# New slot tables for the work carried beside the attention, and the output copies moved from ScalarE to VectorE

### Which function is being tuned?

```python
h = take(projection, x)                                  # (4, 1024, 256)
q, k, v = split(layernorm(h) @ W_qkv + b_qkv)
sim = -(q_row_2 - 2 * q @ k.T + k_col_2) / denom         # per head; norms of q, k and x
h = h + softmax(sim) @ v @ W_proj + b_proj
g = gelu(bitlinear(layernorm(h), W1, b1))                # exact gelu
h = h + bitlinear(g, W2, b2)
# bitlinear: weights round(W / mean|W|) in -1..1; rows x * 127 / max|x| rounded; matmul; scales; bias
```

### Which lines change?

The tables that put each item in a slot are replaced by four explicit ones (`FULL`, `FULL_2`, `FIRST`, `LAST`); an item's place in its slot's list is its place in the order of every engine. The copy of a finished output half goes from ScalarE, where it followed the exponentials of the slot that ends the half, to VectorE one slot later, ahead of that slot's items; the inversion of the softmax sums stands behind the items of its slot instead of ahead of them. The second half of `diag` becomes an item of its own, and `up` waits for the `gq` that reads the same buffer.

```diff
-R_ITEMS = preparation(xT=(0, 0, 1, 1), q=((2, 3), (4, 5), (6, 7), (16, 17)),
-                      k=((18, 19), (22, 23), 27, 27), v=(46, 46, (47, 48), (49, 50)),
-                      xsum=2, sq=(6, 18), sk=(24, 28), absq=20, diag=28, qrow=(29, 30), stat=(37, 41),
-                      fold=42, split=(44, 45, 52, 55), stage=52)
-F_ITEMS = feed_forwards(proj=(8, 9, 10, 11, 12, 13, 14, 15), rstd=16,
-                        xq=(17, 18, 20, 21, 26, 32, 36, 40), xqT=(19, 20, 21, 24, 31, 34, 38, 42),
-                        up=(20, 21, 24, 25, 33, 36, 40, 44),
-                        gelu=((range(0, 4), 26), (range(4, 8), 45)),
-                        gq=(28, 31, 34, 38, 47, 50, 53, 56), gT=(31, 34, 38, 42, 51, 54, 57, 60),
-                        down=(32, 35, 39, 43, 52, 55, 58, 61), store=62)
...
+FULL = {
+    0: [("xT", 0)], 1: [("xT", 1)], 3: [("xT", 2)], 4: [("xT", 3)], 5: [("qa", 0), ("q", 0)],
+    6: [("ka", 0), ("k", 0)], 7: [("proj", 0)], 8: [("proj", 1)], 9: [("proj", 2)],
+    10: [("proj", 3), ("proj", 4)], 11: [("proj", 5), ("proj", 6)], 12: [("proj", 7)],
+    13: [("qa", 1), ("rstd", 0), ("load", 0), ("xq", 0)], 14: [("q", 1)], 15: [("qa", 2), ("xq", 1)],
+    16: [("q", 2), ("xqT", 0), ("xq", 2)], 17: [("up", 0)], 18: [("xqT", 1)], 20: [("xq", 3), ("xqT", 2)],
+    21: [("xq", 4), ("up", 1)], 22: [("xqT", 3), ("up", 2)], 23: [("up", 3), ("xq", 5)],
+    24: [("gelu", range(0, 4)), ("k", 1), ("qa", 3), ("q", 3)], 25: [("gq", 0), ("k", 2), ("k", 3)],
+    29: [("sk", 1), ("sq", 0)], 30: [("sk", 0), ("gq", 1), ("sq", 1)], 31: [("xqT", 4), ("diag", 0)],
+    32: [("gT", 0)], 33: [("gq", 2), ("down", 0)], 34: [("gT", 1)], 35: [("down", 1), ("gq", 3)],
+    36: [("stat", 0)], 37: [("absq", 0), ("xsum", 0), ("v", 0)],
+    38: [("xqT", 5), ("xq", 6), ("qrow", 0), ("xq", 7)], 39: [("qrow", 1)], 40: [("gT", 2)], 41: [("up", 4)],
+    42: [("up", 5)], 43: [("gT", 3), ("base", 0)], 44: [("diag", 1), ("down", 2), ("xqT", 6)], 45: [("up", 6)],
+    46: [("xqT", 7), ("stat", 1), ("down", 3), ("up", 7), ("gelu", range(4, 8))],
+    47: [("gq", 4), ("v", 1), ("fold", 0), ("v", 2)], 48: [("split", ("k", 0)), ("gq", 5), ("split", ("q", 0))],
+    49: [("split", ("k", 1)), ("gT", 4), ("stage", 0), ("gather", 0)], 52: [("gq", 6)],
+    54: [("gT", 5), ("gq", 7)], 55: [("va", 3)], 56: [("v", 3)], 57: [("down", 4), ("stats", 1)],
+    58: [("gT", 6)], 59: [("split", ("q", 1)), ("down", 5)], 60: [("gT", 7)], 62: [("norm", 1)],
+    63: [("down", 6), ("down", 7), ("store", 0)],
+}
...
+FULL_2 = {s: [it for it in its if it[0] not in ("gather", "stats", "norm")] for s, its in FULL.items()}
...
+FIRST = {
+    0: [("stats", 0), ("norm", 0), ("xT", 0), ("xT", 1)], 2: [("wload", 0)], 6: [("xT", 2)], 7: [("xT", 3)],
+    8: [("qa", 0)], 9: [("gather", 0), ("q", 0)], 10: [("qa", 1)], 11: [("q", 1)], 12: [("qa", 2)],
+    13: [("q", 2)], 14: [("qa", 3)], 15: [("q", 3)], 16: [("ka", 0)], 17: [("k", 0), ("load", 0)],
+    18: [("ka", 1), ("stats", 1)], 19: [("k", 1)], 20: [("absq", 0), ("sq", 0), ("ka", 2), ("k", 2)],
+    21: [("xsum", 0), ("ka", 3)], 22: [("k", 3)], 23: [("qrow", 0)], 24: [("qrow", 1), ("sq", 1)],
+    25: [("norm", 1)], 28: [("base", 0), ("wabs", 0)], 29: [("sk", 0)], 30: [("sk", 1)], 32: [("diag", 0)],
+    33: [("stat", 0)], 34: [("wsum", 0)], 35: [("diag", 1)], 39: [("wsum", 1)],
+    40: [("stat", 1), ("fold", 0), ("split", ("k", 0))], 41: [("va", 0)], 42: [("v", 0)], 43: [("tern", 0)],
+    47: [("split", ("q", 0)), ("tern", 1)], 48: [("stage", 0)], 49: [("va", 1)], 50: [("v", 1)],
+    51: [("wT", 0)], 52: [("wT", 1)], 53: [("split", ("k", 1)), ("wT", 2)], 54: [("va", 2)],
+    55: [("split", ("q", 1)), ("v", 2)], 56: [("wT", 3)], 57: [("va", 3)], 58: [("v", 3)],
+}
...
+LAST = {
+    9: [("proj", 0)], 10: [("proj", 1)], 11: [("proj", 2)], 12: [("proj", 3)], 13: [("proj", 4)],
+    14: [("proj", 5)], 15: [("proj", 6)], 16: [("proj", 7)],
+    22: [("rstd", 0), ("load", 0), ("xq", 0), ("xq", 1)], 23: [("xqT", 0), ("xqT", 1)],
+    24: [("xq", 2), ("up", 0)], 25: [("up", 1), ("xq", 3)], 26: [("xqT", 2)], 27: [("xq", 4)], 28: [("xqT", 3)],
+    29: [("up", 2), ("up", 3), ("xqT", 4), ("gelu", range(0, 4))],
+    30: [("gq", 0), ("up", 4), ("gq", 1), ("gT", 0)], 31: [("xq", 5)], 32: [("gT", 1)],
+    33: [("down", 0), ("gq", 2)], 34: [("xqT", 5)], 36: [("xq", 6)], 38: [("gq", 3)], 40: [("up", 5)],
+    41: [("xqT", 6)], 45: [("xq", 7)], 46: [("base", 0)], 49: [("xqT", 7)],
+    50: [("gT", 2), ("up", 6), ("up", 7), ("down", 1), ("gT", 3), ("gelu", range(4, 8))],
+    51: [("down", 2), ("down", 3)], 53: [("gq", 4), ("gq", 5)], 54: [("gT", 4), ("gq", 6)], 55: [("gT", 5)],
+    56: [("down", 4), ("gq", 7)], 57: [("gT", 6)], 58: [("down", 5)], 59: [("gT", 7)], 60: [("down", 6)],
+    61: [("down", 7)], 62: [("store", 0)],
+}
...
+                  ("diag", 1, 2),
...
+ROUNDS = {-1: plan(PRE_ITEMS), 0: plan(FIRST), 1: plan(FULL), 2: plan(FULL_2), 3: plan(LAST), 4: plan(TAIL_ITEMS)}
...
-                if s % NT == 0:
-                    if s > 0:
-                        take_o(b, s // NT - 1)
-                    elif b > 0:
-                        take_o(b - 1, OGS - 1)
                 carried()
 
-            def take_o(b, og):
-                act.wait_ge(pv_done, (b * OGS + og + 1) * NT)
-                half, before = og % HALVES, b * NG + og // HALVES
-                if half == 0 and before > 0:
-                    act.wait_ge(attn_in, before * 16 * GH)
-                    act.wait_ge(sums_in, before * 16)
-                nc.scalar.copy(o_sb[:, half * HALF:(half + 1) * HALF], o_ps[:, og % 2, :]).then_inc(o_read, 1)
-
-            run(setup, items_of, slot, lambda: take_o(B - 1, OGS - 1), act)
+            def close():
+                pass
+
+            run(setup, items_of, slot, close, act)
 
         @block.sync
         def _(sp):
...
                     step.wait()
-                    for c in range(4):
+                    if arg == 1:
+                        dve.wait_ge(unit_free, base + first[("qrow", 1)] + 1)
+                    for c in range(4 * arg, 4 * arg + 4):
                         last = V.tensor_scalar(diag[:, c, :], ident[:], stat[:, c:c + 1], None, ALU.mult)
                     last.then_inc(diag_ready, 1)
                 elif name == "qrow":
                     r = 64 * arg
                     V.tensor_reduce(stat[r:r + 64, 7:8], bank[r:r + 64, :], AX.X, ALU.max)\
                         .then_inc(unit_free, 1)
-                    if arg == 1:
-                        dve.wait_ge(unit_free, base + first[it] + 1)
-                        step.wait()
-                        for c in range(4, 8):
-                            last = V.tensor_scalar(diag[:, c, :], ident[:], stat[:, c:c + 1], None, ALU.mult)
-                        last.then_inc(diag_ready, 1)
                 elif name == "stat":
                     by_head = [bank[:, c * D:(c + 1) * D].rearrange("p (h d) -> p h d", d=HD) for c in range(2)]
                     if arg == 0:
@@ -1110,6 +1086,8 @@
...
                 elif name == "up":
                     step.wait()
+                    if beta * NT + t >= 4:
+                        dve.wait_ge(gq_ready, beta * NT + t - 3)
                     for c in range(2):
                         u = base + first[it] + c
                         dve.wait_ge(unit_full, u + 1)
@@ -1179,15 +1157,29 @@
                     pass_wait(dve, passed_dve)
                     dve_wide["now"] = dve.value_load(wide[0:1, 0:1], min_val=0, max_val=1)
                     row_maxima(b, 0)
-                elif s % GROUP == 2 and g > 0:
+                if s % NT == 1:
+                    if s > 1:
+                        take_o(b, s // NT - 1)
+                    elif b > 0:
+                        take_o(b - 1, OGS - 1)
+                carried()
+                if s % GROUP == 2 and g > 0:
                     invert(b, g - 1)
                 if s == 2 and b > 0:
                     invert(b - 1, NG - 1)
-                carried()
                 if s % GROUP == GROUP - 1 and g + 1 < NG:
                     row_maxima(b, g + 1)
 
+            def take_o(b, og):
+                dve.wait_ge(pv_done, (b * OGS + og + 1) * NT)
+                half, before = og % HALVES, b * NG + og // HALVES
+                if half == 0 and before > 0:
+                    dve.wait_ge(attn_in, before * 16 * GH)
+                    dve.wait_ge(sums_in, before * 16)
+                V.tensor_copy(o_sb[:, half * HALF:(half + 1) * HALF], o_ps[:, og % 2, :]).then_inc(o_read, 1)
+
             def close():
+                take_o(B - 1, OGS - 1)
                 invert(B - 1, NG - 1)
 
             run(setup, items_of, slot, close, dve)
```

More of the change, by code:

```diff
@@ L43, in table @@
 def table(*rows):
-    items = {s: [] for s in range(SLOTS)}
+    items = {}
     for name, arg, s in rows:
-        items[s].append((name, arg))
+        items.setdefault(s, []).append((name, arg))
     return items
```

(23 more changed lines are left out.)

### What does the profiler show before the change?

One profiled execution on the slowest core, in us unless ns is written; L12 is line 12 of the kernel. 1 busy time (PEld: TensorE's weight loads), 2 busy tenths in 40 slices (PEclk: granted clock), 3 DMA queues, 4 the chain that ended last, 5 costly groups with the idle time before them and its releaser, 6 DMA issues.

```text
span 925.7 us, 11807 instructions
## 1 busy us (share of the span) xinstructions
PE 722.7 (78%) x4308; PEld 265.3 (29%) x4308; DVE 485.7 (52%) x1091; ACT 571.5 (62%) x602; POOL 167.4 (18%) x156
## 2 busy tenths in 40 slices
PE   0750699999799989859999889589999777984464
PEld 0320222233233323223333223133242222323122
DVE  5684024355425767765343769637036374413895
ACT  0000578777687777656877687378878858780222
POOL 4320031052021200700011103500102034001110
PEclk9995699999899999979999999799999798997666
DMA  4106946085735341822870705336646045111001
GB/s 131 45 11 154 223 116 102 14 128 193 134 67 99 55 60 21 140 87 52 191 132 5 111 1 94 73 104 118 170 65 110 5 75 86 26 46 24 1 0 46
DMA packets 31874, 76.78 MB, mean 83 GB/s; under 512 B 12608, under 2 KB 14272, under 8 KB 31296
## 3 DMA queue, kind: packets, MB, share of 16 engines
q1 hardware_dynamic: 27648, 66.50, 36.2%
q0 software_dynamic: 3072, 8.39, 3.8%
q10 hardware_dynamic: 1088, 1.05, 0.4%
HBM read 49.69 MB, written 21.76 MB: 77 GB/s over the span
## 4 chain that ended last, share of the span: by engine, by line
PE 46%; DVE 17%; ACT 14%; issue 5%; DMA 5%; POOL 4%; SPq 2%; DVEq 0%; ACTq 0%; POOLq 0%
PE o_ps L511 17%; PE s_ps L561 13%; ACT probs L616 11%; PE m_ps L436 4%; PE m_ps L467 3%; PE m_ps L497 2%; DVE hid L1116 2%; ACT hid L602 2%; POOL h L774 2%; DVE sg L1074 2%; PE m_ps L445 2%; PE m_ps L482 1%; DMA parts_dram<-work 1%; DMA qh<-parts_dram 1%; DVE hid L1078 1%
## 5 line engine op out<-in xcount | busy, mean ns | idle before, releaser
L616 ACT ACTIVATE probs<-s_ps 128x1024 f32<-128x1024 f32 x512 | 492.4, 1026 | 231.0 <-PE s_ps L561 230.9
L511 PE MATMUL o_ps<-probs,vs 128*32 128x512 f32 x2048 | 280.8, 621 | 0.6 <-ACT probs L616 0.6
L561 PE MATMUL s_ps<-qh,kh 64*128 64x512 f32 x1024 | 212.8, 474 | 80.9 <-ACT probs L616 42.4
L561 PEld LDWEIGHTS s_ps<-qh,kh 64*128 64x128 f32 x1024 | 85.5, 190 | 242.6 <-ACT probs L616 186.0
L436 PE MATMUL m_ps<-xT,wqkv 128*128 128x512 f32 x128 | 66.7, 628 | 1.3 <-DVE xT L949 0.8
L511 PEld LDWEIGHTS o_ps<-probs,vs 128*32 128x32 f32 x2048 | 40.8, 109 | 86.9 <-issue 85.4
L960 DVE TENSOR_SCALAR qk<-m_ps,bqk 128x512 f32<-128x512 f32 x32 | 23.8, 749 | 75.0 <-PE m_ps L436 75.0
L822 POOL TENSOR_TENSOR h<-h,b_row 128x256 f32<-128x256 f32 x32 | 25.5, 796 | 193.0 <-DVE xq L1079 193.0
L497 PE MATMUL m_ps<-w2T,gqT 128*128 128x256 bf16 x256 | 37.8, 296 | 26.9 <-DVE gqT L1126 22.9
L602 ACT ACTIVATE hid<-hid 128x1024 f32<-128x1024 f32 x32 | 31.8, 1047 | 42.5 <-DVE hid L1116 42.5
L1116 DVE SCALAR_TENSOR_TENSOR hid<-m_ps,sx,b_row 128x512 f32<-128x512 f32 x64 | 45.2, 745 | 21.4 <-PE m_ps L482 21.3
(11 more groups left out here) (116 smaller groups left out, 667.7 us busy)
## 6 DMA issues: line engine op xcount, KB each, us to landing
parts_dram<-work SPq DMA_DIRECT2D x32, 512.0 KB
qh<-parts_dram SPq DMA_DIRECT2D x96, 128.0 KB
kh<-parts_dram SPq DMA_DIRECT2D x32, 256.0 KB
kh<-parts_dram SPq DMA_DIRECT2D x32, 128.0 KB
attn<-o_sb SPq DMA_DIRECT2D x64, 64.0 KB
a_div<-inv_dram SPq DMA_DIRECT2D x64, 64.0 KB, 2.3
out_h<-h SPq DMA_DIRECT2D x4, 1024.0 KB, 6.9
kh<-parts_dram SPq DMA_DIRECT2D x32, 112.0 KB
```

Source lines behind the costliest of these rows:

```text
L511: last = nc.tensor.matmul(o_ps[32 * hh:32 * hh + 32, og % 2, :], vs[og // HALVES % 2][:, j, hh, :], probs[:, s % 2, hh, :], start=(j == 0) ...
L561: last = nc.tensor.matmul(s_ps[:, n % 2, a, :], kh[g % 2][r, p, j * P:(j + 1) * P], qh[g % 2][r, p, half * HALF:(half + 1) * HALF], start= ...
L616: nc.scalar.activation(probs[:, s % 2, 2 * p:2 * p + 2, :], s_ps[:, n % 2, :, :], ACT.Exp).then_inc(exp_done, 1)
```

### What were the times without the change?

| | us |
|---|---|
| median of 3 executions | 931.71 (930.18 to 932.64) |
| the profiled execution | 927.41, span 925.7 |
| TensorE busy (matmul) | 722.7, 78% of the span |
| ScalarE busy | 571.5, 62% |
| VectorE busy | 485.7, 52% |
| GpSimd busy | 167.4, 18% |
| first output copy starts; last output copy starts | 120.48; 831.73 |
| the copy, 32 times | 0.594 each (median) |

### What happened to the run time?

The edit saved 4.2% of the run time.

The changed kernel takes 890.08 us (median; 887.26 to 893.92), against 930.94 us for the kernel before, in the runs behind this comparison: a ratio of 0.9577, 95% interval 0.9513 to 0.9641. The profiled execution took 887.26 us, its span 885.5 us, 40.2 us less than before.

A forecast was written before the change was run, and what follows sets the result against it. TensorE sets the pace where a slot carries a product, VectorE's item order where a product waits for its bank. 14 + 4 + 3 = 21 us off 931.7 gives 911 us, 8 in 10 between 888 and 937.

The forecast's parts named there:

- 14 us from the second and third rounds: Second and third rounds: the new tables give back 7 us a round, 14 in all.
- 4 from the copies: Output-half copies moved off ScalarE: they count only in slots without a carried product, 4 us for all 32.
- 3 from the first and fourth rounds: First round and fourth round (173.20 us, 147.55 of matmul): may give 3 us between them.
- The second and third rounds wait for VectorE's fold, which waits for GpSimd.: Second round: VectorE's fold starts after 4.20 us waiting for GpSimd, its first instruction takes 5.07, and TensorE's transposed tile waits behind.
- those 14 us: Waits in one eight-slot stretch of the second round, 14.0 of about 23 us; the tables should return most, also in the third.
- the crowding: From slot 47 on, fold, three splits, four gq and inversion crowd VectorE, taking back half and leaving 7 us a round.

### Why was the prediction right in direction and short in size?

The forecast was 911 us, 21 less than before, as a sum of 14 us from the second and third rounds, 4 from the copies and 3 from the first and fourth rounds; measured are 890.08 us. That this lies in the stated range of 888 to 937 us is owed to the width of the range: no step of the sum has the 19.2 us that the fourth round gained.

The main cause is the tables, and not the copies. With the new tables and the copies left on ScalarE the kernel took 886.57 us, 0.9524 of before; with the copies moved and the tables left it took 936.04 us, 1.005 of before. Two repairs in the tables are shown by runs. Moving GpSimd's gathers and addition away from the fold (a chain of small instructions of VectorE that prepares the next sequence), in the old tables, took 21.7 us off (931.71 to 910.04). Taking the feed-forward's products out of the two gelu slots of the last round, in the new ones, put 11.6 us back (890.08 to 901.7).

- *The second and third rounds wait for VectorE's fold, which waits for GpSimd.* Right. TensorE waited 10.79 and 10.68 us for a bank that VectorE could only empty behind the fold. Part of that was a root behind eight gathers of GpSimd; another part, which the prediction gave as the duration of an instruction (5.07 us) without a reason, was GpSimd too: the instruction began at 390.41 us, between the starts of two additions of GpSimd that ran from 390.28 to 395.44, and ended 0.04 us after them; with GpSimd out of the way it took 0.23 us. The Trainium skill ("SBUF — State Buffer", "Who interferes with whom") says that GpSimd and some VectorE instructions, `tensor_scalar` in some of its modes among them, take one port pair in turn, and that the later one blocks for the whole of the other. The runs here agree: two `tensor_scalar` that began 0.13 and 0.45 us after an addition of GpSimd took 5.07 and 4.12 us, and 0.17 to 0.23 us with no addition beside them.
- *Most of those 14 us come back in each of two rounds, and half is lost again because VectorE's work crowds into the last slots.* Right for the fold, too small for the crowding, and incomplete. The two rounds gained 13.0 and 9.4 us against 7 each. The eight slots of the old fold gave back 14.9 and 13.8 us, as the sum had it. The crowding took more than the 7 us allowed for: VectorE waits 3.87 us at the third split for a write to end, TensorE waits 6.87 and 7.99 us for the next sequence's loads at the ends of these rounds, and their last eight slots take 30.1 and 30.9 us, 10.5 and 12.1 more than before. What made up for it is not in the sum: the other 48 slots of each round gained 8.7 and 7.6 us. TensorE's four waits of 2.39 to 2.41 us behind the gelus of these rounds are gone too; two of them lay in these 48 slots, two in those of the old fold.
- *The copies give 4 us.* Too much. The argument was that they fill idle time of ScalarE, and it holds for all of them: in the changed kernel ScalarE still waits 202.4 us for scores, and with the new tables the kernel is no slower with the copies on ScalarE (0.9524 against 0.9577 of before, with intervals that overlap). In the old tables the move even costs 5 us, as the waits behind the fold grew to 14.41 and 12.44 us.
- *The first and fourth rounds give 3 us between them.* This is the step that failed. The fourth round gained 19.2 us and the first nothing (about 10 us gained in its slots 24 to 47 and as much lost in the next eight, where TensorE waits 12.37 us for VectorE, which itself waits for a transfer). The row was there, 173.20 us with 147.55 of matmul in the fourth round, but nothing was made of its 26 us without matmul. Two waits among them were TensorE standing for 6.04 and 6.05 us while ScalarE loaded a table, made four gelus and loaded the table back. The new table puts items with products of the feed-forward into those two slots, three and five of them, so that TensorE has work while ScalarE is away; with them moved out again the round took 167.9 us instead of 156.1.
- *What an idle TensorE costs afterwards* was not in the sum. Behind the two waits at the fold and the two at the gelus of the fourth round TensorE worked at the lower of its two granted levels, 1.2 GHz, instead of 2.4: behind the one of 6.04 us the mean granted clock from 728.91 to 732.40 was 0.50, and eight products of the attention took 1.93 us, against 1.07 ahead of it, where the clock was 1.00. In the eight slots around the fold the mean granted clock was 0.83 before and 1.00 after; in the fourth round it was 0.94 and 0.99. The Trainium skill ("TensorE: Matmul & The Clock Gate", "What's actually happening") has these two levels and the fall behind idleness; the trace agrees, with 0.50 and 1.00.

Of the 40.2 us between the two profiles, the two repairs as measured come to 28.2 (8.2 in each of two rounds, 11.8 in the fourth). The first of them was measured in the old tables; that it is worth as much in the new ones is argued from the stretches, not shown. The other 12 were not isolated: 6.0 us lie in the second and third rounds, as what is left of larger gains and of the loss in the last slots, 7.4 in the fourth, and 1.6 the other way ahead of the first. The fourth round had three more waits before, of 2.16 to 2.17 us, for a transposed tile that VectorE empties late; the changed one has a single wait of 2 us, of 2.04.

### What carries over to other kernels?

Where engines run fixed lists in order, look for the two or three longest waits of the engine that sets the pace and follow each back over every engine: here a root and an addition on GpSimd, which was 18% busy, cost 21.7 us. Work that takes ScalarE out of the main loop (a change of its function table and the gelus) should have independent products beside it. And size every stage with waits in it: moving 32 copies off an engine that was waiting anyway gave nothing.

### What did the runs show of the hardware?

A VectorE instruction on 128x16 numbers took 4.12 and 4.47 us beside a GpSimd addition of 4.5 us over 128x2048, and 5.07 beside two, of 0.71 and 4.48 us, against 0.17 to 0.23 us alone. TensorE came out of waits of 4.19, 6.04 and 10.79 us at the lower granted clock: eight products that take about 1.06 us took 1.89 to 1.94. A change of ScalarE's function table took 1.28 us, so that four gelus of 3.90 us kept it from the exponentials for 6.5. The copy of 128x512 out of an output bank took 0.682 us on VectorE and 0.594 on ScalarE.
